# A selective scan over eight groups: the group loop written out in the program

**Profile.** One profiled execution on the slowest core, in us unless ns is written; L12 is line 12 of the kernel. 1 busy time (PEld: TensorE's weight loads), 2 busy tenths in 40 slices (PEclk: granted clock), 3 DMA queues, 4 the chain that ended last, 5 costly groups with the idle time before them and its releaser, 6 DMA issues.

```text
span 3001.6 us, 47469 instructions
## 1 busy us (share of the span) xinstructions
PE 2796.2 (93%) x14440; PEld 2185.6 (73%) x14440; DVE 1910.2 (64%) x3691; ACT 1484.3 (49%) x2471; POOL 1092.1 (36%) x907
## 2 busy tenths in 40 slices
PE   7999999999989989999999999999999999999997
PEld 5777777777768766777777777777777777777776
DVE  3655665556564447667666666666666666666686
ACT  2433443334444337546456456456456456456452
POOL 1111111111020014454454454454454454554553
PEclk9999999999999979999999999999999999999998
DMA  3100100100112124123123123123223222223221
GB/s 120 57 25 28 35 28 28 35 24 28 32 43 70 39 60 135 54 64 87 54 58 90 53 58 93 51 61 84 60 57 85 64 56 82 64 55 85 64 73 43
DMA packets 111784, 178.57 MB, mean 59 GB/s; under 512 B 25280, under 2 KB 37296, under 8 KB 111472
## 3 DMA queue, kind: packets, MB, share of 16 engines
q1 hardware_dynamic: 111584, 176.05, 20.3%
HBM read 164.72 MB, written 11.27 MB: 59 GB/s over the span
## 4 chain that ended last, share of the span: by engine, by line
PE 40%; issue 10%; DVE 6%; POOL 6%; ACT 1%; SPq 0%; DVEq 0%; POOLq 0%; DMA 0%; ACTq 0%
PE scan_ps_a L87 6%; PE scan_ps_a L89 6%; PE scan_ps_a L88 6%; PE scan_ps_r L2587 4%; PE scan_ps_out L87 3%; PE scan_ps_out L88 3%; PE scan_ps_out L89 3%; PE scan_ps_r L2599 2%; PE scan_ps_r L2610 2%; PE scan_ps_l L2573 2%; DVE scan_cv L2178 1%; PE scan_ps_l L2574 1%; POOL scan_w_lo L1759 1%; DVE scan_dec L2221 1%; POOL all_dt_lo L1759 1%
## 5 line engine op out<-in xcount | busy, mean ns | idle before, releaser
L2178 DVE SCALAR_TENSOR_TENSOR scan_cv<-scan_ps_a,scan_conv,scan_cv 128x511 f32<-128x511 f32 (+2 forms) x480 | 358.7, 747 | 145.0 <-ACT scan_cv L1920 133.7
L1759 POOL TENSOR_TENSOR scan_w_lo<-scan_w_raw,scan_w_hi 128x512 fp32r<-128x512 f32 x192 | 263.9, 1375 | 432.4 <-ACT scan_w_hi L1891 432.4
L87 PE MATMUL scan_ps_a<-all_xnT_hi,scan_w_hi 128*128 128x512 f32 x768 | 320.1, 417 | 15.6 <-issue 13.2
L89 PE MATMUL scan_ps_a<-all_xnT_hi,scan_w_lo 128*128 128x512 f32 x768 | 303.3, 395 | 0.0
L2221 DVE TENSOR_TENSOR scan_dec<-scan_dec,scan_cbm 128x512 f32<-128x512 f32 x256 | 283.1, 1137 | 31.3 <-ACT scan_dec L1968 31.3
L88 PE MATMUL scan_ps_a<-all_xnT_lo,scan_w_hi 128*128 128x512 f32 x768 | 302.7, 394 | 0.0
L87 PE MATMUL scan_ps_out<-scan_wo_hi,scan_yg_hi 128*128 128x512 f32 x512 | 216.1, 422 | 63.7 <-DVE scan_yg_lo L2278 62.4
L657 ACT ACTIVATE attn_prob<-attn_prob,attn_row_min 128x128 f32<-128x128 f32 (+3 forms) x256 | 144.2, 563 | 259.3 <-DVE attn_row_min L804 256.1
L1920 ACT ACTIVATE scan_cv<-scan_ps_a,scan_conv 128x512 f32<-128x512 f32 x160 | 123.7, 773 | 197.6 <-PE scan_ps_a L89 195.3
L88 PE MATMUL scan_ps_out<-scan_wo_lo,scan_yg_hi 128*128 128x512 f32 x512 | 211.4, 413 | 0.0
L89 PE MATMUL scan_ps_out<-scan_wo_hi,scan_yg_lo 128*128 128x512 f32 x512 | 210.0, 410 | 0.0
(11 more groups left out here) (345 smaller groups left out, 7343.1 us busy)
## 6 DMA issues: line engine op xcount, KB each, us to landing
scan_w_raw<-in_m_w_in SPq DMA_DIRECT2D x288, 256.0 KB, 2.7
scan_ecs<-ecs_scratch SPq DMA_DIRECT2D x96, 256.0 KB, 4.0
scan_wo_raw<-in_m_w_out SPq DMA_DIRECT2D x64, 256.0 KB, 2.8
attn_wq_raw<-in_w_qk SPq DMA_DIRECT2D x40, 256.0 KB, 2.8
attn_wo_raw<-in_w_o SPq DMA_DIRECT2D x32, 256.0 KB, 2.9
middle_w_raw<-in_w_gate_up SPq DMA_DIRECT2D x24, 256.0 KB, 2.7
val_scratch<-attn_prob SPq DMA_DIRECT2D x16, 256.0 KB, 2.3
attn_val<-val_scratch SPq DMA_DIRECT2D x16, 256.0 KB, 2.7
```

The costliest lines, as they stand in the source:

```text
L87: pe.matmul(out, l_hi, r_hi, start=start, stop=False)
L89: return pe.matmul(out, l_lo, r_hi, start=False, stop=stop)
L1759: pool.tensor_tensor(w_lo[n % RING][:, :, :], w_raw[n % RAW][:, :, :], f32(w_hi[n % RING][:, :, :]), ALU.subtract).then_inc(w_lo_done, 1)
L2178: ins = dve.scalar_tensor_tensor(out=cv[n % 2][:, k:SEQ], in0=bank[:, 0:SEQ - k], scalar=conv_sb[:, n, CONV_K - 1 - k:CONV_K - k], in1=cv[ ...
```

**Old kernel.**

| what | before |
|---|---|
| median of 3 runs | 3003.55 us (3001.14 to 3006.15) |
| the profiled execution's own time | 3003.41 us |
| its span | 3001.6 us |
| TensorE busy (matmul) | 2796.2 us, 93% |
| VectorE busy | 1910.2 us, 64% |
| ScalarE busy | 1484.3 us, 49% |
| GpSimd busy | 1092.1 us, 36% |
| mean granted TensorE clock | 0.974 |
| instruction queues (q8 and q14) | 107 packets, 1.75 MB, and 93 packets, 0.76 MB |

**Computes.**

```python
proj = hidden_states @ in_proj_w.T
gate, xBC, dt = jnp.split(proj, [INTER, INTER + CONV_DIM], axis=-1)
xBC = jax.nn.silu(conv(xBC) + conv_b)            # 4 taps along the sequence
x, Bm, Cm = jnp.split(xBC, [INTER, INTER + NG * SS], axis=-1)
y = _ssd(x, Bm, Cm, D, dt, dt_bias)              # chunks of 128 tokens
yg = y * jax.nn.silu(gate)
rstd = rsqrt(mean(square(yg_g), axis=-1) + EPS)  # per group of 1024 channels
out = (yg_g * rstd) * norm_w
return out @ out_proj_w.T
```

**Modification.** In `in_loop` a Python loop takes the place of the hardware loop on all five engines, so that the 7 groups are written out one after the other with `i` a constant in each; rows, their order and the operations in them stay.

```diff
             row(0, -1, 1)
-            with engine.Fori(0, MG - 1) as i:
+            for i in range(MG - 1):
                 row(i, 0, BATCH + 1)
                 row(i, 1, BATCH + 1)
             row(MG - 1, 0, BATCH)
             row(MG - 1, 1, BATCH, True)
```

**Estimate beforehand.** The prediction took TensorE to bound the scan: 13.2 us of idle time at six loop returns and some 3 us from the clock give 15.9 us, so 3003.55 - 15.9 = 2987.6 us, range 2979 to 2994 us.

**Outcome.** Change in run time: -0.41%.

| what | before | after |
|---|---|---|
| median device time, 6 runs each | 3003.91 us (3000.39 to 3006.15) | 2991.23 us (2987.76 to 2994.02) |
| ratio, 95% interval | | 0.9959 [0.9946, 0.9971] |
| profiled execution: own time, span | 3003.41, 3001.6 us | 2990.43, 2988.6 us |
| instructions in the trace | 47,469 | 43,011, with 64 records of matmuls missing |

A forecast was written before the change was run, and what follows sets the result against it.

The forecast's parts named there:

- TensorE's loop returns lie on the path, 13.2 us: Scan loop: TensorE idles before a new group's first projection at six returns, about 2.2 us each; 13.2 us go.
- The last group's straight row shows how long the others will be: Last group's first row, already straight, lasts 114.97 us; six such rows last 689.82 instead of 705.75 us, 15.9 us go.
- The register work behind waits and addresses is hidden: Scan rows: removing register work adds nothing; straight row's busy time, 108.11 us, lies between the loop rows' 107.15 and 109.53.
- Some 3 us more from the clock: Four of six return rows run at clock 0.96 instead of 0.97, 1.3 us more busy time each; some 3 us go.
- Straight code may starve the engines of instructions: Rival: a 2.2 us stall in each of 14 rows adds 31 us, about 3018 us; slower by over 0.2%: 0.03.

**Why the prediction was right.**

The main cause: TensorE, which bounds the scan, stood idle 2.04 to 2.36 us at each of six returns of its hardware loop, 13.2 us in all. Writing the loop out takes these idle times away, and so does a hint of the branch with the loop kept; what TensorE waits for in them is not shown. The forecast of 2987.6 us (2979 to 2994) met 2991.23 us.

- *TensorE's loop returns lie on the path, 13.2 us.* Right. After the change no such wait is left, and the six rows that held a return have 11.7 us less idle time (1.5 us less than the 13.2). With only TensorE's program written out the kernel took 2991.11 us, with all but TensorE's 3005.33 us, beside 3003.67 us before on that chip.
- *The last group's straight row shows how long the others will be.* Right: it lasted 114.97 us, and the six rows now last 114.83 to 114.98 us. They gained 16.2 us, 15.9 were forecast.
- *The register work behind waits and addresses is hidden.* Right, but not for the reason given, that the straight row's busy time lies between those of the loop's rows: busy time leaves register instructions out, so it could not show this. A run does: with the groups in straight code and the number still in a register, 47,429 instructions instead of 43,075, the kernel took 2988.06 us.
- *Some 3 us more from the clock.* In the rows with a return right, even more (4.5 us of busy time). But the step that missed is that the rows between were left out of the sum as if unchanged: the six second rows of the groups went from 659.26 to 661.90 us. Two of them had run without a fall of the clock (1.00) and now run at 0.98 like the other four, which is 1.4 us of the 2.6. Over all twelve rows TensorE's busy time fell by 4.5 - 2.9 = 1.6 us only. The span of the two profiled executions fell by 13.0 us where 15.9 were forecast, and these 2.6 us are most of the difference; the 3.6 us between forecast and median are no more than runs of one kernel differ by (2987.76 to 2994.02 us).
- *Straight code may starve the engines of instructions.* It did not: no such wait of TensorE is in the trace of the loop's stretch, and fewer bytes of code were moved (2.05 for 2.51 MB).

The return was also tested by itself: the loop kept, with the hint of its branch, has no such idle time left and took 2994.07 us, and TensorE's branch there lasted 0.34 to 0.38 us for 3.35 to 3.67 us before. The hinted loop's rows were as short as the unrolled ones (690.24 for 689.58 us), so unrolling as such was not needed. TensorE's compare and branch took 83 ns at the loop's end, where it is not taken; the 2.04 to 2.36 us of idle time at a return are 25 to 28 times that. What the engine waits for within the branch is open.

Not settled: the second rows lengthened also where the clock did not change, by 0.3 us each (four rows, 440.20 to 441.40 us). VectorE's decay products took 1169 ns each in the changed kernel and 1182 ns with all but TensorE written out, but 1138 ns before and 1128 ns with the number in a register. They are not enough to explain it: with all but TensorE written out the four second rows at a clock of 0.98 took 109.96 to 110.03 us, no longer than before. The cause is open.

**What to carry to other kernels.**

Look for "issue" waits that come once per turn of a hardware loop on the engine that bounds the stage: their sum is a first estimate of the gain of writing out that engine's loop, or of a hint of its branch (here 13.2 us, and the time fell by 12.7), and here the other engines' loops could stay. A turn that the kernel already has in straight code is a good measure of what will be left: 114.97 us, and the rows came to 114.83 to 114.98 us. Count the rows that do not hold the wait as well: of the clock falls taken away at the returns here, two came back in second rows, which went from a clock of 1.00 to 0.98.

**What the runs showed of the hardware.**

- A taken loop return of the kernel before left TensorE idle for 2.04 to 2.36 us and ScalarE for 2.4 us on average (14.5 us in six). VectorE and GpSimd show no such row among their waits; that they lost nothing is not shown, as it may lie within their waits for data. TensorE's branch lasted 3.35 to 3.67 us where it was taken, 0.34 to 0.38 us with the hint, and 0.08 us at the loop's end, where it is not taken and TensorE shows no idle time.
- Of TensorE's idle times at the six returns, those of 2.36, 2.36, 2.30 and one of 2.08 us were followed by a fall of its clock, another of 2.08 and one of 2.04 us were not. Where it fell, the clock was 0.79 in the 8 us behind the return, with 30 instead of 40 matmuls begun.
- With the group number in a register TensorE's program executed 88 more instructions per group (17,059 for 16,443, without the matmuls' own records), and its rows were as long as with constants: 688.79 and 689.58 us for six.
